# Block attention on image patches: the strips of an image are shared by half strips

## The diff under test

Each core of an image now takes seven full strips, one half (32 token columns) of a strip in the middle and one half of the short last strip. Widths are padded to 512 pixels on the host, heights no longer. A core has 16 units again: the half strip of 128 tokens first, then 124 and 128 in turn, and last a unit of 32 columns and 3 token rows, 96 tokens. The last column of the first and the last unit has the bias column of its own, so the copies of these two units are split by column (all but the last, and the last), and those of the unit before the last are whole. The missing fourth row of the last unit is cleared in QKG by GpSimd, after the unit two before it has been scored and turned; scoring and turning the last unit wait for that. DRAM holds the units one behind the other.

```diff
 START_WARM_UPS, END_WARM_UPS = 8, 5
-def block_attention_kernel(nc, x, params, out, C1):
+def block_attention_kernel(nc, x, params, out, units, C1):
     fp32 = mybir.dt.float32
     ALU = mybir.AluOpType
     ACT = mybir.ActivationFunctionType
     AX = mybir.AxisListType
     CH = 128 // HALVES
-    STRIPS, STRIP_SIZE = x.shape
     ROWS = PATCH // HALVES
     GROUPS = 2
-    UNITS = GROUPS * STRIPS
...
-    ntoks = (TOK, STRIP_SIZE // (128 * ROWS * PATCH) - TOK)
+    wide = [columns for columns, sides in units]
+    tall = [sides for columns, sides in units]
+    ntoks = [columns * sides for columns, sides in units]
+    LAST = UNITS - 1
+    NARROW = min(wide) * SIDE
+    assert all(SIDE * c == (NARROW if u % GROUPS and u != LAST else TOK) for u, c in enumerate(wide))
+    assert all((s == SIDE) == (u != LAST) for u, s in enumerate(tall)) and UNITS % GROUPS == 0
...
-            return ROWS * PARTCOLS * ntoks[u % GROUPS]
...
+            return ROWS * PARTCOLS * ntoks[u]
...
+        def tile_start(u, q):
+            return TILE // SIDE * tall[u] * q
         def tile_size(u, q):
-            return min(TILE, ntoks[u % GROUPS] - TILE * q)
+            return min(tile_start(u, q + 1), ntoks[u]) - tile_start(u, q)
...
-            n, g = divmod(u, GROUPS)
-            first = 128 * (g * HALVES * part_size(0) + h * part_size(u))
-            return t[n, first:first + 128 * part_size(u)].rearrange("(p f) -> p f", p=128)
+            first = 128 * (HALVES * sum(part_size(v) for v in range(u)) + h * part_size(u))
+            return t[first:first + 128 * part_size(u)].rearrange("(p f) -> p f", p=128)
...
-                nc.gpsimd.memset(QKG[:, kind, 1, :, ntoks[1]:TOK], 0.0).then_inc(pads_made, 1)
+                nc.gpsimd.memset(QKG[:, kind, 1, :, NARROW:TOK], 0.0).then_inc(pads_made, 1)
+            g = LAST % GROUPS
+            pool.wait_ge(scored, LAST - GROUPS + 1)
+            pool.wait_ge(g_turned, LAST - GROUPS + 1)
+            for kind in range(KINDS):
+                short = QKG[:, kind, g, :, :].rearrange("p c (t s) -> p c t s", s=SIDE)[:, :, :, tall[LAST]:SIDE]
+                nc.gpsimd.memset(short, 0.0).then_inc(pads_made, 1)
...
-                n, g = divmod(u, GROUPS)
+                g = u % GROUPS
                 for j in range(first, last):
                     h, kind = PROJECTIONS[j]
                     act.wait_ge(projected, PARTS * u + j + 1)
-                    made = PS[:, proj_bank(u, j), 0:row_size(u)]
-                    kept = QKG[:, kind, g, PARTCOLS * h:PARTCOLS * (h + 1), 0:ntoks[g]]
-                    if n == STRIPS - 1:
-                        made = made.rearrange("p (c t s) -> p c t s", c=PARTCOLS, s=SIDE)
-                        kept = kept.rearrange("p c (t s) -> p c t s", s=SIDE)
-                        nc.scalar.activation(kept[:, :, :, 0:SIDE - 1], made[:, :, :, 0:SIDE - 1], ACT.Identity,
+                    made = PS[:, proj_bank(u, j), 0:row_size(u)].rearrange("p (c t s) -> p c t s", c=PARTCOLS, s=tall[u])
+                    kept = QKG[:, kind, g, PARTCOLS * h:PARTCOLS * (h + 1), :].rearrange(
+                        "p c (t s) -> p c t s", s=SIDE)[:, :, 0:wide[u], 0:tall[u]]
+                    if u in (0, LAST):
+                        end = wide[u] - 1
+                        nc.scalar.activation(kept[:, :, 0:end, :], made[:, :, 0:end, :], ACT.Identity,
                                              bias=bias[:, kind:kind + 1])
-                        nc.scalar.activation(kept[:, :, :, SIDE - 1], made[:, :, :, SIDE - 1], ACT.Identity,
+                        nc.scalar.activation(kept[:, :, end, :], made[:, :, end, :], ACT.Identity,
                                              bias=bias[:, END_BIAS + kind:END_BIAS + kind + 1]).then_inc(qkg_kept, 1)
                     else:
-                        nc.scalar.activation(kept, made.rearrange("p (c t) -> p c t", c=PARTCOLS), ACT.Identity,
+                        nc.scalar.activation(kept, made, ACT.Identity,
                                              bias=bias[:, kind:kind + 1]).then_inc(qkg_kept, 1)
...
+                    dve.wait_ge(pads_made, 2 * KINDS)
                 g = u % GROUPS
                 nc.vector.transpose(GT[:, g, :, :, :].rearrange("p q c f -> p c q f"),
...
-                    place = rows[:, :, TILE * q:TILE * q + size]
+                    place = rows[:, :, tile_start(u, q):tile_start(u, q) + size]
...
+                if u == LAST:
+                    pe.wait_ge(pads_made, 2 * KINDS)
...
+                    mixes = OF[quarter(q), g, :, PARTCOLS * h:PARTCOLS * (h + 1), :]
+                    if tall[u] == SIDE:
+                        mixes = mixes[:, :, :, 0:size]
+                    else:
+                        mixes = mixes.rearrange("p r c (t s) -> p r (c t) s", s=SIDE)[:, :, :, 0:tall[u]]
                     mm = nc.tensor.matmul(PS[:, out_bank(u, h) + q, 0:ROWS * PARTCOLS * size], WO[quarter(q), :],
-                                          OF[quarter(q), g, :, PARTCOLS * h:PARTCOLS * (h + 1), 0:size],
-                                          start=True, stop=True)
+                                          mixes, start=True, stop=True)
...
+def units_of(part, height, width):
+    strips, half = -(-height // STRIP), -(-width // (PATCH * SIDE)) * SIDE // 2
+    whole = strips // 2 - 1
+    found = [(whole * STRIP, SIDE, half * part, half)]
+    for n in range(whole):
+        row = ((whole + 1) * part + n) * STRIP
+        found += [(row, SIDE, half, width // PATCH - half), (row, SIDE, 0, half)]
+    last = (strips - 1) * STRIP
+    return found + [(last, (height - last) // PATCH, half * part, half)]
...
-    rows = -(-height // (STRIP * parts)) * STRIP
-    strips, strip_size = rows // STRIP, ch * STRIP * width
-    padded = np.zeros((images, ch, parts * rows, width), x.dtype)
-    padded[:, :, :height, :] = x
+    padded = np.zeros((images, ch, height, -(-width // (PATCH * SIDE)) * PATCH * SIDE), x.dtype)
+    padded[:, :, :, :width] = x
...
+    units = [units_of(part, height, width) for part in range(parts)]
+    shapes = [(columns, sides) for row, sides, column, columns in units[0]]
+    size = sum(ch * PATCH * PATCH * columns * sides for columns, sides in shapes)
...
+        pixels = [pixels_of(padded[image], unit).reshape(-1) for unit in units[part]]
+        in_maps.append({"x": np.concatenate(pixels), "params": at_end if part else inside})
```

More of the change, by code:

```diff
@@ L23, in block_attention_kernel @@
     CH = 128 // HALVES
-    STRIPS, STRIP_SIZE = x.shape
     ROWS = PATCH // HALVES
     GROUPS = 2
-    UNITS = GROUPS * STRIPS
+    UNITS = len(units)
     SLOTS = 8
@@ L118, in part_size @@
         def part_size(u):
-            return ROWS * PARTCOLS * ntoks[u % GROUPS]
+            return ROWS * PARTCOLS * ntoks[u]
         def row_size(u):
-            return PARTCOLS * ntoks[u % GROUPS]
+            return PARTCOLS * ntoks[u]
+        def tile_start(u, q):
+            return TILE // SIDE * tall[u] * q
         def tile_size(u, q):
-            return min(TILE, ntoks[u % GROUPS] - TILE * q)
+            return min(tile_start(u, q + 1), ntoks[u]) - tile_start(u, q)
         def kept_before(u, h):
@@ L245, in _ @@
             for h in range(HALVES):
-                store(UNITS - 1, h)
+                store(LAST, h)
         @block.vector
@@ L288, in add_x @@
                 dve.wait_ge(out_made, HALVES * u + h + 1)
-                rows = slot_part(u, h).rearrange("p (f t) -> p f t", t=ntoks[u % GROUPS])
+                rows = slot_part(u, h).rearrange("p (f t) -> p f t", t=ntoks[u])
                 for q in range(TILES):
                     size = tile_size(u, q)
-                    place = rows[:, :, TILE * q:TILE * q + size]
+                    place = rows[:, :, tile_start(u, q):tile_start(u, q) + size]
                     made = PS[:, out_bank(u, h) + q, 0:ROWS * PARTCOLS * size].rearrange("p (f t) -> p f t", t=size)
@@ L458, in lay_out_params, with pixels_of, build_program @@
     return par
[L461 to L474, removed]
+def units_of(part, height, width):
[7 more added lines that the diff above has]
+    return found + [(last, (height - last) // PATCH, half * part, half)]
+def pixels_of(image, unit):
+    row, sides, column, columns = unit
+    pixels = image[:, row:row + sides * PATCH, column * PATCH:(column + columns) * PATCH]
+    pixels = pixels.reshape(image.shape[0], sides, HALVES, PATCH // HALVES, columns, HALVES, PATCH // HALVES)
+    return pixels.transpose(5, 0, 2, 3, 6, 4, 1)
+def build_program(size, units, c1, param_width):
     fp32 = mybir.dt.float32
     nc = bass.Bass("TRN2", target_bir_lowering=False)
-    x = nc.dram_tensor("x", [strips, strip_size], fp32, kind="ExternalInput").ap()
+    x = nc.dram_tensor("x", [size], fp32, kind="ExternalInput").ap()
     params = nc.dram_tensor("params", [128, param_width], fp32, kind="ExternalInput").ap()
-    out = nc.dram_tensor("out", [strips, strip_size], fp32, kind="ExternalOutput").ap()
```

(36 more changed lines are left out.)

## The program it belongs to

```python
y = einsum('oc,bchw->bohw', w_ptg, x) + b_ptg       # 64 -> 48 channels
y = pad(y, H8 and W8 up to 512)                      # zeros, also where the bias would be
yb = pixel_unshuffle(pixel_unshuffle(y, 8), 4)       # blocks of 16 tokens, 1024 features for each of q, k, g
sa = softmax(einsum('bik,bjk->bij', qn, qt), axis=2)
o  = einsum('bij,bjc->bic', sa, g)                   # back to pixels, cut to 504 x 504
out = einsum('oc,bchw->bohw', w_out, o) + b_out + x
```

## The kernel as it stood

| what | value |
|---|---|
| time, median of 3 (lowest to highest) | 211.52 us (210.67 to 211.88) |
| the profiled execution's own time | 210.38 us |
| its span on the slowest core | 208.8 us (cores 206.4 to 208.8) |
| bytes moved by this core | 66.61 MB, mean 319 GB/s |

### One profiled run, no edit

One profiled execution on the slowest core, in us unless ns is written; L12 is line 12 of the kernel. 1 busy time (PEld: TensorE's weight loads), 2 busy tenths in 40 slices (PEclk: granted clock), 3 DMA queues, 4 the chain that ended last, 5 costly groups with the idle time before them and its releaser, 6 DMA issues.

```text
span 208.8 us, 5316 instructions; the slowest of 8 cores (206.4 to 208.8 us)
## 1 busy us (share of the span) xinstructions
PE 176.7 (85%) x2085; PEld 57.1 (27%) x2087; DVE 138.5 (66%) x240; ACT 79.1 (38%) x158; POOL 0.9 (0%) x9
## 2 busy tenths in 40 slices
PE   6397989689999999999999999999997989696100
PEld 1123232324242424242323233232323232332000
DVE  0004438569797979697969787887874877969800
ACT  2064544063535353535353434443344736210000
POOL 1000000000000000000000000000000000000000
PEclk9889999999999999999999999999999999999555
DMA  5999999999999999999999999999999999999991
GB/s 152 240 309 322 344 329 340 341 348 368 312 327 304 328 311 324 333 321 333 308 329 324 312 315 325 323 324 309 314 326 313 341 396 346 340 364 339 406 340 76
DMA packets 9527, 66.61 MB, mean 319 GB/s; under 512 B 1184, under 2 KB 1312, under 8 KB 5408
## 3 DMA queue, kind: packets, MB, share of 16 engines
q1 hardware_dynamic: 4896, 33.25, 55.7%
q10 hardware_dynamic: 4608, 33.03, 40.3%
HBM read 33.25 MB, written 33.03 MB: 317 GB/s over the span
## 4 chain that ended last, share of the span: by engine, by line
PE 42%; DMA 31%; DVE 13%; issue 4%; ACTq 3%; ACT 1%; DVEq 0%; SPq 0%
PE PS L338 26%; DMA out<-X 16%; DMA X<-x 12%; DVE X L294 9%; PE PS L385 6%; PE PS L369 5%; DMA par<-params 3%; ACTq L222 3%; PE PS L350 3%; DVE OF L282 2%; PE PS L356 1%; ACT QKG L205 1%; DVE GT L277 1%; DVEq L43 0%; ACT QKG L200 0%
## 5 line engine op out<-in xcount | busy, mean ns | idle before, releaser
L338 PE MATMUL PS<-X,par 128*32 128x512 f32 (+1 forms) x768 | 96.0, 602 | 6.4 <-DMA par<-params 3.4
L294 DVE SCALAR_TENSOR_TENSOR X<-PS,par,X 128x512 f32<-128x512 f32 (+1 forms) x128 | 85.3, 730 | 0.1
L205 ACT ACTIVATE QKG<-PS,par 128x512 f32<-128x512 f32 (+1 forms) x84 | 56.9, 680 | 72.8 <-PE PS L338 66.9
L385 PE MATMUL PS<-OF,par 32*128 32x512 f32 (+1 forms) x256 | 37.5, 640 | 4.6 <-DVE X L294 3.7
L277 DVE STREAM_TRANSPOSE GT<-QKG 128x1024 f32<-128x1024 f32 x16 | 19.9, 1245 | 30.2 <-ACT QKG L205 28.6
L338 PEld LDWEIGHTS PS<-X,par 128*32 128x32 f32 x768 | 19.3, 110 | 59.2 <-issue 57.4
L282 DVE STREAM_TRANSPOSE OF<-PS 128x1024 f32<-128x1024 f32 x16 | 20.0, 1249 | 5.0 <-PE PS L369 4.8
L350 PE MATMUL PS<-QKG 128*64 128x64 f32 x512 | 19.2, 225 | 3.9 <-issue 2.4
L350 PEld LDWEIGHTS PS<-QKG 128*64 128x64 f32 x512 | 16.7, 137 | 17.4 <-issue 17.4
L369 PE MATMUL PS<-GT,PT 32*32 32x256 f32 x512 | 21.4, 386 | 0.2
L385 PEld LDWEIGHTS PS<-OF,par 32*128 32x128 f32 x256 | 10.6, 182 | 14.4 <-issue 14.2
(11 more groups left out here) (13 smaller groups left out, 14.1 us busy)
## 6 DMA issues: line engine op xcount, KB each, us to landing
X<-x SPq DMA_DIRECT2D x16, 1024.0 KB, 24.0
out<-X ACTq DMA_DIRECT2D x16, 1024.0 KB, 24.3
X<-x SPq DMA_DIRECT2D x16, 992.0 KB, 24.4
out<-X ACTq DMA_DIRECT2D x16, 992.0 KB, 24.5
par<-params SPq DMA_DIRECT2D x1, 160.0 KB, 10.5
par<-params SPq DMA_DIRECT2D x1, 51.5 KB, 7.0
```

What stands on the lines that cost most here:

```text
L205: nc.scalar.activation(kept, made.rearrange("p (c t) -> p c t", c=PARTCOLS), ACT.Identity, bias=bias[:, kind:kind + 1]).then_inc(qkg_kept, 1)
L294: nc.vector.scalar_tensor_tensor(out=place, in0=made, scalar=bias[:, OUT_BIAS:OUT_BIAS + 1], in1=place, op0=ALU.add, op1=ALU.add).then_inc ...
L338: mm = nc.tensor.matmul(PS[quarter(r), proj_bank(u, j), 0:row_size(u)], W[:, kind, :], slot_rows(u, h, r, 1), start=True, stop=True)
L385: mm = nc.tensor.matmul(PS[:, out_bank(u, h) + q, 0:ROWS * PARTCOLS * size], WO[quarter(q), :], OF[quarter(q), g, :, PARTCOLS * h:PARTCOLS ...
```

## Expected

The prediction took the transfers to bound the kernel at the end. From 211.5 us it subtracted 2.5 us for 0.92 MB less, giving 209.0 us, range 207.2 to 210.8 us; chance of faster by over 0.5%: 0.82.

## Timing with the edit

Faster: a run takes 1.5% less time than it did.

| | before | after |
|---|---|---|
| time, median of 4 (lowest to highest) | 211.59 us (210.67 to 211.88) | 208.30 us (207.54 to 208.72) |
| the profiled execution's own time | 210.38 us | 208.04 us |
| its span on the slowest core | 208.8 us (core 0) | 206.5 us (core 6) |
| MB moved by that core | 66.61 | 65.69 |

The ratio is 0.9852, with an interval of 0.9823 to 0.988: 3.3 us less. The forecast was 209.0 us in a range of 207.2 to 210.8 us.

The account below looks back on a forecast made before the run.

Parts of the forecast that it names:

- The main cause: At the end the transfers bound the kernel; the smaller last unit takes 0.46 MB from its loads and as much from its stores.
- The price of a byte: 0.92 MB are 2.9 us at the middle's 320 GB/s or 2.2 us at the end's 421 GB/s; 2.5 us taken.
- the backlog ahead of the last store: After the last vector work at 197.46 us, 2.5 MB are outstanding: a 1.0 MB last store behind about 1.5 MB of older stores.
- The compute side has to move up about as far, or the stores come too late to use the time.: At the end, compute must come earlier by about the 2.5 us of transfers; 1.8 us estimated, the backlog covering the rest.
- The estimate of 1.8 us of earlier compute: Last units: eight 0.65 us additions shrink by a quarter, last projections shrink, unit 14's copies are whole; 1.8 us earlier.
- the pair of 0.57 and 0.48 us: Split copies that the prediction placed in unit 14, the unit before the last, and counted as no longer split.
- The added work: Unit 0 gains six small last-column copies; only the last small one delays the start, by 0.2 to 0.5 us.
- a pair of 1.05 us: Unit 0: a pair of copies takes at most 1.05 us, so it keeps up with TensorE's 1.17 us a part.
- The slower outcome that it named: Six small copies delay the start 2.9 us, later loads inherit it, 1.8 us returns: 212.6 us; slower by over 0.5%: 0.05.
- The clearings on GpSimd: Three clearings on GpSimd come a unit ahead of their use and should be hidden.
- the engines never idle before the end: The DMA engines stay busy until the end, up to 200 us; given as the reason for taking 2.5 us.

## Looking back

### Why the prediction was right, and the steps that missed

**The main cause.** The kernel moves 0.92 MB less on each core, and its end is set by its transfers. With the change complete but the last unit's loads and stores at their old size, the time was that of the kernel before (ratio 1.0012, 0.9988 to 1.0037). With the kernel before and only the last unit's transfers cut by those 0.92 MB (the rest of its slots is old data), the time fell by 2.3 us (ratio 0.9894, 0.9848 to 0.9939). The change itself gave 3.3 us in one comparison with the kernel before and 2.2 us in another (ratios 0.9852 and 0.9889). The prediction named this cause. Whether the shorter compute adds something once the transfers are short stays open up to about 1 us, since the intervals are about 0.5% to either side. The busy shares couldn't have told it: between 60 and 100 us TensorE is busy for 39.3 of 40 us in the kernel before, and the DMA share is 1.01.

**The price of a byte.** The prediction took 0.92 MB at rates of the profile between 320 and 421 GB/s and forecast 2.5 us. Measured were 3.3 and 2.2 us in the two comparisons, whose intervals overlap (0.9823 to 0.988, 0.9835 to 0.9943), and 2.3 us for the transfers alone. So the size was right within what these runs tell apart.

**The place.** The prediction argued from the backlog ahead of the last store, as if the end were special. The end isn't needed: with as many bytes cut from unit 9, in the middle, the kernel before took 207.34 us (ratio 0.9891, 0.9837 to 0.9945), though a difference of up to about half the gain would not show. A reading that fits is that the load of every unit waits for the store of the unit eight before it, and that the DMA share is 0.99 to 1.01 from 10 to 190 us in the slowest cores before and after the change, so that a byte saved early moves what follows; how the gain travelled from unit 9 to the end wasn't traced.

**The step that failed: "The compute side has to move up about as far, or the stores come too late to use the time."** It had to move hardly at all. In the profiles before and after the change, the last addition ended at 198.2 and 198.0 us in the mean of the eight cores, and the spans ended at 207.9 and 204.8 us. What became shorter is the time in which the stores drain behind the last addition, from 9.7 to 6.8 us. With only the transfers cut and every instruction of compute as before, this drain took 7.7 us in the mean, with the transfers at their old size and the shorter compute 9.7 us. The prediction's own figure left room for it: 1.5 MB of older stores ahead of the last one cover 3.6 us at 421 GB/s, more than the gain.

The estimate of 1.8 us of earlier compute was too high as well. The last twelve additions became 0.94 us shorter. Those of the last unit went from 676 to 607 ns or from 738 to 607 ns, 10 to 18% for 14 to 25% fewer elements, and not by a quarter. The whole copies of the unit before the last and the shorter projections brought nothing that shows (the pair of 0.57 and 0.48 us that the prediction quotes for that unit is one of the last unit, with 372 and 124 elements). In the slowest cores of the two profiles the transposition of the last unit's g starts at 176.98 us where it started at 176.91 us, and the last addition ends 0.65 us earlier; that core's first scores had come 2.0 us later, so this pair alone would not decide it. In the mean of the eight cores it is 189.5 us from the first matmul to the last addition before the change, and 189.7 us after.

**The added work.** For the six copies of unit 0 that became pairs, the prediction expected the start 0.2 to 0.5 us later; it was 0.16 us. Its reason doesn't hold: it set a pair of 1.05 us against a mean of 1.17 us for TensorE to make a part. The last parts came every 0.86 us, and pairs of 1.05 us would have fallen behind by 0.19 us at each, about 0.6 us over the last three (an estimate from these two numbers). They kept up because a pair split by column takes 0.86 us from start to start, so this step came out right by luck. With whole copies in the first unit of the changed kernel the ratio was 0.9892 (0.986 to 0.9924), no different within the noise. The slower outcome that it named (212.6 us, all six small copies in series) didn't come. The clearings on GpSimd end at 162.6 us, 14 us ahead of their first use, hidden as forecast.

**The range.** 207.2 to 210.8 us held 208.30 us. The gains of the two comparisons differ by 1.1 us (3.3 and 2.2 us), more than the forecast of 2.5 us is off from either, so that a forecast this close is in part luck.

### What to carry to other kernels

Where the DMA share is 1.0 over nearly the whole span and the loads wait for stores, count the bytes first: 0.92 MB less per core was worth 2.2 to 3.3 us here, at the end and in the middle alike within the noise, and a shorter compute of the last unit was worth at most 0.3 us as long as the bytes stayed. The cheap test is to change the size of one transfer and leave the compute alone, then the reverse. Before a wait or an added instruction is priced from the chain of waits, compare the pace of starts in both kernels, and take the pace where the chain runs and not a mean over the whole group: a chain that goes through ScalarE in one and TensorE in the other can have the same pace.

### What the runs showed of the hardware

The rates depend on the mix. While loads and stores run together, between 60 and 140 us, the slowest core before and after the change moves 320 to 328 GB/s; in the last 30 us, when only stores are left, core 0 of before moved 351 GB/s (180 to 190 us) and 421 GB/s (195 to 200 us), and the slowest core with the transfers at their old size, or with only the transfers cut, 353 GB/s (195 to 200 us). The Trainium skill, "DMA: Bandwidth & Descriptors", section Specifications, gives an HBM limit of about 358 GB/s per core and a fabric ceiling of 435 GB/s. The trace agrees for the windows at 353 GB/s and shows that some cores pass 358 near the end (421 GB/s); the 320 GB/s of the mixed middle is below either.

For nearly the same bytes the load queue takes 1.4 times the engines' time of the store queue (56.0% against 40.2% in the changed kernel).

Not all cores are saturated to the end. Already in the kernel before, where the slowest core had a DMA share of 1.02 from 195 to 200 us, cores 1 and 4 had 0.45 and 0.43 from 195 to 197.5 us, with their last additions ending only at 201.3 and 201.2 us. The prediction took it that the engines never idle before the end, and this holds for the slowest core. The window of core 1 of before:

```profile
...
195.00:197.50 2.50, 1.13 (x8) 0.34 (x8) 2.50 (x5) 0.00 (x0) 0.00 (x0) 1.00 0.45 190
...
```

On core 4 of the change, TensorE waited for loads after 100 us, and the engines then had gaps. The waits (who waited for whom: us, times, longest) and the windows of that core:

```profile
...
PE PS L355 <- DMA X<-x: 7.4, 5, 2.3
...
```

```profile
...
190.00:195.00 5.00, 2.77 (x36) 1.10 (x37) 4.15 (x6) 0.00 (x0) 0.00 (x0) 1.00 0.65 236
195.00:200.00 5.00, 1.14 (x8) 0.17 (x8) 3.91 (x8) 0.00 (x0) 0.00 (x0) 0.53 0.90 371
...
```

Such waits for loads after 100 us appear on 7 of 8 cores of the change (up to 7.4 us) and on 2 of 8 of the kernel before (up to 1.2 us). Core 4 still ended at 204.4 us, before the slowest. Since these waits appear as well with the transfers at their old size (all 8 cores, 1.9 to 6.4 us), they aren't due to the saved bytes; what makes them wasn't tested.

ScalarE's copies show the cost of a short and of a strided piece: 262 ns for 12 elements a partition and 574 ns for 372 in the split by column of the last unit, but 483 ns for 124 elements taken one in four in the split by row. On a straight line through the first two, 124 elements would be 359 ns (an estimate). The new pair is 0.84 us by these means, the old one 1.06 us.
